# First normalisation in halves, statistics on TensorE, pre-activations on VectorE, later queries and keys ahead of the values

**Profiler page.** The page is one execution under the profiler, slowest core; times in us unless marked ns, Lnnn a source line. Parts: engine busy times, 40 slices in busy tenths (PEclk is TensorE's granted clock), DMA queues, the critical chain, the costliest instruction groups (busy, mean ns, idle before and its releaser), DMA issues.

```text
span 359.9 us, 4561 instructions; the slowest of 8 cores (356.8 to 359.9 us)
## 1 busy us (share of the span) xinstructions
PE 312.8 (87%) x1720; PEld 125.6 (35%) x1720; DVE 273.0 (76%) x404; ACT 196.2 (55%) x255; POOL 108.9 (30%) x97
## 2 busy tenths in 40 slices
PE   0458967999999998999899999789999999999960
PEld 0117323442332332232232333134355554644450
DVE  6977867779678676987989889754818776599954
ACT  3745430063454374666768777886552665598030
POOL 6804530022022022088702888165002010000005
PEclk9995898999999999999899999999989999999995
DMA  6918999100000894805952800000000000000004
GB/s 119 270 20 205 256 205 202 5 0 0 3 0 1 154 198 83 265 2 110 215 111 82 248 3 0 3 0 2 0 0 2 0 2 0 1 3 0 0 2 175
DMA packets 11942, 26.51 MB, mean 74 GB/s; under 512 B 6864, under 2 KB 8912, under 8 KB 10896
## 3 DMA queue, kind: packets, MB, share of 16 engines
q1 hardware_dynamic: 9328, 23.70, 28.5%
q10 hardware_dynamic: 2592, 2.52, 2.9%
HBM read 24.47 MB, written 1.70 MB: 73 GB/s over the span
## 4 chain that ended last, share of the span: by engine, by line
PE 48%; issue 20%; DMA 9%; ACT 9%; DVE 8%; SPq 2%; ACTq 2%; POOLq 1%; POOL 1%; DVEq 0%
PE acc L701 11%; PE ring L685 8%; DMA bias<-tab 6%; PE ring L635 6%; PE ring L748 5%; PE ring L667 4%; PE ring L655 4%; PE ring L768 3%; ACT zp L885 3%; ACT xn L923 3%; DMA bias<-L_conv_mlp_b 2%; PE acc L592 2%; DVE ring L1072 2%; ACTq L872 1%; POOLq L186 1%
## 5 line engine op out<-in xcount | busy, mean ns | idle before, releaser
L1072 DVE CUSTOM_DVE_ANT_1 ring<-ring,bias 128x1024 f32<-128x1024 f32 x64 | 77.6, 1239 | 11.9 <-PE ring L667 9.8
L885 ACT ACTIVATE zp<-zp 128x1024 f32<-128x1024 f32 x64 | 66.1, 1050 | 22.5 <-issue 10.3
L701 PE MATMUL acc<-zp,v 128*64 128x512 f32 x256 | 68.8, 620 | 2.6 <-ACT zp L885 2.6
L569 POOL TENSOR_TENSOR zp<-zp,bias 128x1024 f32<-128x1024 f32 x16 | 37.8, 2362 | 107.7 <-ACT zp L878 107.7
L1079 DVE TENSOR_TENSOR zp<-ring,bias 128x1024 f32<-128x1024 f32 x48 | 58.0, 1220 | 10.0 <-PE ring L685 8.9
L685 PE MATMUL ring<-qk 64*128 64x512 f16 x384 | 53.8, 382 | 0.5 <-DVE zp L1079 0.2
L667 PE MATMUL ring<-qk 64*128 64x512 f16 x128 | 35.5, 384 | 6.8 <-DVE cm L1072 2.4
L635 PE MATMUL ring<-xn,room 128*128 128x512 f16 x144 | 34.4, 387 | 0.6 <-DVE xn L373 0.6
L768 PE MATMUL ring<-xn,room 128*128 128x512 f16 x144 | 31.7, 379 | 0.0
L685 PEld LDWEIGHTS ring<-qk 64*128 64x128 f16 x384 | 17.1, 95 | 37.2 <-issue 12.5
L878 ACT ACTIVATE zp<-ring 128x1024 f32<-128x1024 f32 x16 | 16.4, 1022 | 18.7 <-PE ring L685 17.0
(11 more groups left out here) (149 smaller groups left out, 438.9 us busy)
## 6 DMA issues: line engine op xcount, KB each, us to landing
bias<-tab SPq DMA_DIRECT2D x14, 952.0 KB, 18.1
room<-L_ffn_W SPq DMA_DIRECT2D x2, 2304.0 KB, 10.5
bias<-tab ACTq DMA_DIRECT2D x2, 952.0 KB, 15.6
room<-L_conv_qkv_w SPq DMA_DIRECT2D x1, 1728.0 KB, 11.7
t<-x SPq DMA_DIRECT2D x3, 512.0 KB, 7.8
out<-t SPq DMA_DIRECT2D x4, 256.0 KB, 2.5
qk<-L_conv_proj_w SPq DMA_DIRECT2D x2, 288.0 KB, 5.1
out<-t ACTq DMA_DIRECT2D x2, 256.0 KB, 2.1
```

The lines of the kernel that those rows point to most:

```text
L569: nc.gpsimd.tensor_tensor(scores, scores, score_bias(u, j), ALU.add).then_inc(S["pool_added"], 1)
L701: last = nc.tensor.matmul(acc[SEAT * hh:SEAT * (hh + 1), f, :], v[:, j, 2 * p + hh, :], zp[:, (u * NT + j) % Z, hh, :], start=first, stop= ...
L885: nc.scalar.activation(probs(u, j), probs(u, j), ACT.Exp, scale=SCALE).then_inc(S["p_ready"], 1)
L1072: nc.vector.tensor_tensor_reduce(out=image(buf[:, :]), in0=image(buf[:, :]), in1=max_bias(u, hh, i), scale=1.0, scalar=-3.0e38, op0=ALU.ad ...
```

**Old kernel.**

| what | value |
|---|---|
| time, median of 3 (lowest to highest) | 361.31 us (360.42 to 361.47) |
| the profiled execution: its own time, and span of its slowest core | 361.72 us, 359.9 us |
| spans of the eight cores | 356.8 to 359.9 us |
| TensorE matmuls busy | 312.8 us, 87% of the span |
| VectorE busy | 273.0 us, 76% |
| ScalarE busy | 196.2 us, 55% |
| GpSimd busy | 108.9 us, 30% |
| DMA | 26.51 MB, mean 74 GB/s |
| mean granted TensorE clock | 0.960 of full speed |

**Task.**

```python
# layer 0, attention half
n = _ln_c(x)                                  # over the 384 channels of each position, eps 1e-6
qkv = (tokens(n) @ qkv_w + qkv_b)             # 8 heads of 48
attn = einsum(q * scale, k) + _relative_bias(...)
x = x + (softmax(attn) @ v) @ proj_w + proj_b

def _relative_bias(h, w, mlp_w1, mlp_b1, mlp_w2, mlp_b2):
    rel = (coords[:, None, :] - coords[None, :, :]) / denom      # 63 x 63 distinct offsets
    hidden = gelu(rel @ mlp_w1 + mlp_b1, approximate=False)      # 192 hidden
    return transpose(hidden @ mlp_w2 + mlp_b2, (2, 0, 1))        # 8 heads

# layer 0, feed-forward half (weights binarised by groups of rows, outputs scaled by a group maximum)
t = tokens(x)
x = t + bitlinear(gelu(bitlinear(_ln_t(t), W1, b1)), W2, b2)     # 384 -> 1536 -> 384
```

**Patch.** The statistics of the first normalisation: TensorE takes the means from the three channel blocks of the image and the variances from the three blocks of squares, where VectorE summed the blocks first. The first normalisation, its weights and its image are handled by half of the positions; the first three projection tiles take their first half in three passes (high weights, low weights, low image) before the second half is normalised. The pre-activations of the bias network are computed by VectorE alone, over 128 partitions in six pieces instead of 96 in eight that VectorE and GpSimd shared; the low weights move from GpSimd to VectorE. Part of the small loads goes to ScalarE's queue; the image comes in halves, the weights in parts. The first pair's bias is loaded from row 1024 of 3808 on first. TensorE runs 20 matmuls at its start whose results are not read. Queries and keys of the later pairs come before the values and scores of the first units in the list of steps, and the lists of all engines are new. At the end one shared piece of the output (GpSimd adds, ScalarE scales) instead of two.

```diff
-    qkh0.0 qkh1.0 qkh0.1 qk0.0 qk1.0 qk0.1 m0.0 m0.1 m0.2 m0.3 v0 m0.4 m0.5 m0.6 m0.7 v1 ct0 m1.0 m1.1 v2 s0.0 s0.1
-    s0.2 s0.3 m1.2 qkh1.1 m1.3 qk1.1 v3 m1.4 s0.4 m1.5 pv0.0 m1.6 m1.7 pv0.2 s0.5 pv0.1 ct1 s0.6 m2.0 qkh0.2 m2.1
...
+    ta0 ta1 mean0.0 ta2 tb0 ta3 mean0.1 var0.0 tb1 rstd0.0 qka0.0 qka1.0 qka0.1 qkb0.0 qkb1.0 qkb0.1 var0.1 qkc0.0
+    qkc1.0 rstd0.1 qkc0.1 qk0.0 qk1.0 qk0.1 qkh1.1 qk1.1 m0.0 qkh0.2 qk0.2 m0.1 v0 m0.2 m0.3 m0.4 v1 m0.5 qkh1.2
+    m0.6 qk1.2 qkh0.3 qk0.3 m0.7 qkh1.3 qk1.3 m1.0 v2 m1.1 ct0 m1.2 m1.3 m1.4 v3 s0.0 s0.1 s0.2 s0.3 s0.4 m1.5 pv0.0
...
-SHARED_OUTS = (2, 4)
-OWN_OUTS = (0, 1, 3, 5)
-FINISH = (("above", 0), ("above", 1), ("both", 2), ("above", 3), ("both", 4), ("above", 5), ("below", 0), ("below", 1),
-          ("below", 3), ("below", 5))
+SHARED_OUTS = (2,)
+OWN_OUTS = (0, 1, 3, 4, 5)
+FINISH = (("above", 0), ("above", 1), ("both", 2), ("above", 3), ("above", 4), ("above", 5), ("below", 0), ("below", 1),
...
-    def load_bias(eng, p, parts):
-        for r in parts:
-            src = bass.AP(tab.tensor, tab.offset + 2 * p * PTS + r * PITCH, [[1, WD], [PTS, 2], [1, ROW]])
-            eng.dma_start(bias[r * WD:(r + 1) * WD, p % 2, :, :], src).then_inc(bias_in[p], 16)
+    def load_bias(eng, p, first, end, done):
+        for r in range(RT):
+            src = bass.AP(tab.tensor, tab.offset + 2 * p * PTS + r * PITCH + first, [[1, WD], [PTS, 2], [1, end - first]])
+            eng.dma_start(bias[r * WD:(r + 1) * WD, p % 2, :, first:end], src).then_inc(done, 16)
+    def load_x(eng, f):
+        for k in range(KC):
+            eng.dma_start(t[:, k, half(f)], x_v[:, k, half(f)]).then_inc(x_in[f][k], 16)
...
-            for k in range(2):
-                sp.dma_start(w1c[:, k, :], mlp_w1[k].rearrange("(a p) -> p a", a=2)).then_inc(S["mlp_in"], 16)
-            sp.dma_start(b1c, mlp_b1.rearrange("(a p) -> p a", a=2)).then_inc(S["mlp_in"], 16)
+            sp.dma_start(w1c[:, 0, :], mlp_w1.rearrange("k n -> n k")[0:P]).then_inc(S["mlp_in"], 16)
+            sp.dma_start(b1c[:, 0:1], mlp_b1.rearrange("(n a) -> n a", a=1)[0:P]).then_inc(S["mlp_in"], 16)
+            for f in range(2):
+                load_x(sp, f)
+            wqkv = qkv_w.rearrange("(k p) n -> p k n", p=P)
             for k in range(KC):
-                sp.dma_start(t[:, k, :], x_v[:, k, :]).then_inc(x_in[k], 16)
+                sp.dma_start(wtmp[:, k, 0:2 * C], wqkv[:, k, 0:2 * C]).then_inc(wqkv_in[k], 16)
             sp.wait_ge(S["pads"], 2)
-            sp.dma_start(w2p[:, :, 0:HEADS], mlp_w2.rearrange("(a p) n -> p a n", a=2)).then_inc(S["mlp2_in"], 16)
             for c in range(RT):
                 sp.dma_start(b2c[c * 32:c * 32 + HEADS, :], mlp_b2.rearrange("(p a) -> p a", a=1))\
-                    .then_inc(S["mlp2_in"], 16)
-            sp.dma_start(wtmp, qkv_w.rearrange("(k p) n -> p k n", p=P)).then_inc(S["wqkv_in"], 16)
+                    .then_inc(S["b2_in"], 16)
+            sp.dma_start(wtmp[:, :, 2 * C:], wqkv[:, :, 2 * C:]).then_inc(S["wqkv_v_in"], 16)
...
             sp.wait_ge(S["tab_out"], 16 * RT)
-            load_bias(sp, 0, range(RT // 2))
-            load_bias(sp, 1, range(RT))
+            load_bias(sp, 0, HEAD_ROWS, ROW, bias_in[0])
+            load_bias(sp, 0, 0, HEAD_ROWS, bias_rest)
+            load_bias(sp, 1, 0, ROW, bias_in[1])
...
-        for c in range(1, TCH, 2):
-            pre_chunk(pool, nc.gpsimd, c)
...
+        for f in range(2):
+            remainder(pool, nc.gpsimd, 0, f, 0, "xl_pool")
         nc.gpsimd.memset(v[:, :, :, D:], 1.0).then_inc(S["ones"], 1)
...
-        def table_chunk(c):
-            pe.wait_ge(S["hid_ready"], c + 1)
-            g = 32 * (c % RT)
-            for a in range(2):
-                last = nc.tensor.matmul(acc[g:g + 32, c // RT, :], w2p[:, a, :], hid[c][:, a, :], start=a == 0,
-                                        stop=a == 1)
+        def table_first(n):
+            q = HIDDEN.index((0, n))
+            if n == 0:
+                pe.wait_ge(S["mlp2_in"], 48)
+            pe.wait_ge(S["hid_ready"], q + 1)
+            for e in range(2):
+                c = 2 * n + e
+                g = 32 * (c % RT)
+                nc.tensor.matmul(acc[g:g + 32, c // RT, :], w2p[:, 0, :], hid[q][:, half(e)], start=True, stop=False)
+        def table_rest(n):
+            q = HIDDEN.index((1, n))
+            pe.wait_ge(S["hid_ready"], q + 1)
+            for e in range(2):
+                for i in range(2):
+                    c = 4 * n + 2 * i + e
+                    g, of = 32 * (c % RT), seat(i)
+                    last = nc.tensor.matmul(acc[g:g + 32, c // RT, :], w2p[of, 1, :], hid[q][of, half(e)], start=False,
+                                            stop=True)
             last.then_inc(S["tab_made"], 1)
         def means(ln, f):
             buf, done = taken(pe, ("mean", ln, f))
-            pe.wait_ge(S["xs_ready"], (2 * ln + f + 1) * (KC - 1))
-            nc.tensor.matmul(buf[:, 0:HALF], mean_w[:, :], xs[ln][f], start=True, stop=True).then_inc(done, 1)
+            if ln == 0:
+                for k in range(KC):
+                    pe.wait_ge(x_in[f][k], 16)
+                    last = nc.tensor.matmul(buf[:, 0:HALF], mean_w[:, :], t[:, k, half(f)], start=k == 0, stop=k == KC - 1)
+                last.then_inc(done, 1)
+                return
+            pe.wait_ge(S["xs_ready"], (f + 1) * (KC - 1))
+            nc.tensor.matmul(buf[:, 0:HALF], mean_w[:, :], xs, start=True, stop=True).then_inc(done, 1)
         def variances(ln, f):
             buf, done = taken(pe, ("var", ln, f))
+            if ln == 1:
+                pe.wait_ge(S["sqs_ready"], (f + 1) * (KC - 1))
+            squares = range(1 if ln else KC)
+            for k in squares:
+                if ln == 0:
+                    pe.wait_ge(S["sq_ready"], f * KC + k + 1)
+                for i in range(HT2):
+                    at = f * HALF + i * P
+                    last = nc.tensor.matmul(buf[:, i:i + 1], sq[ln][:, k, at:at + P], mean_w[:, 0:1],
+                                            start=ln == 1 or k == i == 0,
+                                            stop=ln == 1 or (k, i) == (KC - 1, HT2 - 1))
             last.then_inc(done, 1)
...
+        def project_part(s, p, part):
+            buf, _ = taken(pe, ("qk", s, p)) if part == 0 else (tiles[PLACE["qk", s, p][0]], None)
+            at = (s * PAIRS + p) * P
+            for n, (w, x_s, k) in enumerate(terms):
+                if n // KC != part:
+                    continue
+                if (s, p, part) == (0, 0, 0):
+                    pe.wait_ge(S["wh_ready"], k + 1)
+                    pe.wait_ge(S["xh_ready"], k + 1)
+                elif (s, p, part) == (0, 0, 1):
+                    pe.wait_ge(S["wl_ready"], k + 1)
+                elif (s, p, part, k) == (0, 0, 2, 0):
+                    normalised(0, 0)
+                nc.tensor.matmul(buf[:, half(0)], w[:, k, at:at + P], xn[:, x_s, k, half(0)],
+                                 start=n == 0, stop=n == len(terms) - 1)
...
-        pe.wait_ge(S["consts"], 3)
-        pe.wait_ge(S["mlp2_in"], 16 * (RT + 1))
-        for c in range(TCH):
-            table_chunk(c)
-        for f in range(2):
-            means(0, f)
-        for f in range(2):
-            variances(0, f)
-        pe.wait_ge(S["masks"], 4)
-        for f in range(2):
-            spread_rstd(0, f)
+        pe.wait_ge(S["consts"], 1)
+        keep_clock(WARM)
...
...
+        with nc.allow_non_contiguous_dma(reason="network weights by partition"):
+            for i in range(2):
+                act.dma_start(w1c[seat(i), 1, :], mlp_w1.rearrange("k n -> n k")[P:MLP]).then_inc(mlpb_in, 16)
+                act.dma_start(b1c[seat(i), 1:2], mlp_b1.rearrange("(n a) -> n a", a=1)[P:MLP]).then_inc(mlpb_in, 16)
+            act.wait_ge(S["pads"], 2)
+            act.dma_start(w2p[:, 0, 0:HEADS], mlp_w2[0:P]).then_inc(S["mlp2_in"], 16)
+            for i in range(2):
+                act.dma_start(w2p[seat(i), 1, 0:HEADS], mlp_w2[P:MLP]).then_inc(S["mlp2_in"], 16)
+        def hidden_out(q):
+            act.wait_ge(S["pre_ready"], q + 1)
+            nc.scalar.activation(hid[q], pre[q].rearrange("p y x -> p (y x)"), ACT.Gelu).then_inc(S["hid_ready"], 1)
+        for q in range(len(HIDDEN) - 1):
+            hidden_out(q)
+        for k in range(KC):
+            square(0, 0, k)
+        hidden_out(len(HIDDEN) - 1)
+        act.wait_ge(S["consts"], 3)
+        deviation(0, 0)
+        def high_weights(k, a):
+            src, high, _ = weight_views(k, a)
+            nc.scalar.activation(high, src, ACT.Copy, scale=WS).then_inc(S["wh_ready"], 1)
+        for k in range(KC):
+            act.wait_ge(wqkv_in[k], 16)
+            high_weights(k, 0)
+        for k in range(KC):
+            high_part(0, 0, k)
+        for k in range(KC):
+            square(0, 1, k)
+        deviation(0, 1)
+        for k in range(KC):
+            high_part(0, 1, k)
```

(152 more changed lines are left out.)

153 lines of the change are left out of this document (64 added, 89 removed).

**After the run.** The edit cost 4.1% of the run time.

| | before | after |
|---|---|---|
| time, median (lowest to highest), us | 361.3 (360.42 to 361.47) | 375.83 (374.91 to 376.41) |
| spans of the eight cores in the profiled execution, us | 356.8 to 359.9 | 366.2 to 374.6 |
| the profiled execution's own time, us | 361.72 | 376.41 |

The changed kernel takes 1.041 times as long, with an interval of 1.0393 to 1.0428. The cores have drawn apart: 3.1 us from the first to the last before, 8.4 us now. One execution of the kernel before, and two of the last experiment, in which part of the chip had a lower clock and which took longer, are left out of these times.

A forecast was written before the change was run, and what follows sets the result against it. TensorE was taken to bound the middle, a chain of small steps the start. 361.3 - 11 (start) - 4 (idle time filled) - 1.5 (end) + 4 (middle) = 348.8 us; predicted 349 us, 341 to 356 in 8 cases of 10.

The forecast's parts named there:

- The largest term of the sum: Start of the kernel: small loads out from behind the image and projections started by halves, 11 us gained.
- The table's matmuls start at about 8 us: Start, TensorE: the table's first matmul, at 14.35 us before, comes at about 8 us with small loads not behind the image.
- First projection at 24 us, third tile done near 38 us, 11 us gained: Start, TensorE: first projection at about 24 us instead of 35.65, third tile near 38 instead of 49.4: 11 us gained.
- The bias table leaves VectorE at about 22 us and lands near 41 us: Start: attention bias table still leaves VectorE at about 22 us; its first-needed part, a quarter smaller, lands near 41 us.
- The later projections fill 4 us of TensorE's idle time: 50 to 65 us: later pairs' projections fill TensorE's idle time beside VectorE's row maxima, 4 us gained.
- The end gains 1.5 us: End: one GpSimd addition of 2.68 us leaves the path, VectorE gets one operation more, 1.5 us gained.
- The middle gives back 4 us: Middle, with projections gone: VectorE, ScalarE and late loads of bias tables limit TensorE more often, 4 us lost.
- The way to the other side: Start: fp32 mean matmuls delay first reciprocal deviation to about 30 us, and bias table; middle loses 8 us: about 364, slower 0.07.

The follow-up runs named there:

- the last experiment: Changed kernel with late loads ahead of the table's store, bias network's small loads ahead of the image, half the third and fourth pair's bias loaded: 362.67 and 363.24 us.
- both moves of loads: Changed kernel with the late loads ahead of the table's store and the bias network's small loads ahead of the image on SyncE's queue: 368.71 us, ratio 1.0185.

**Why the prediction was wrong.**

I forecast 349 us, 12 us faster; the kernel became 14.5 us slower (375.83 against 361.31 us). Two steps failed. The largest term of the sum, 11 us gained at the start, never came: with the new start, but with the small loads of the bias network ahead of the image and the order of the kernel before from the first row maximum on, the kernel took 363.71 us, 1.0049 times the kernel before. And the sum has no price for three small transfers: the small loads of the bias network, which the change puts beside the image; the late biases, which stand behind the bias tables and are now needed early; and row maxima sent to the queries, now during the load of the third pair's bias. Waiting for them is the main cause of the loss.

This is shown by taking the waits away in steps. With the small loads of the bias network put ahead of the image, the time went from 375.83 to 371.68 us; with the three late biases also put ahead of the bias tables, to 368.71 us; with, beside both, only half of the third and fourth pair's bias loaded, to about 363 us. That is 4.1, 3.0 and 5.8 us, 12.9 of the 14.5 us. The last step shortens a load that the kernel before has too, and that kernel was not run so; 5.8 us is the most that it can stand for. From the other side, with all bias loads whole: going back to the old order from the first row maximum on, in which nothing waits early for the late biases and the maxima go out after the third pair's bias has landed, gave 8.0 us (371.68 to 363.71 us).

Step by step:

- *The table's matmuls start at about 8 us, since its loads no longer queue behind the image.* Wrong. They began at 14.19 us, as before. Issued from another queue, the loads did not queue behind the image but travelled beside it, and the last of them took 8.3 us where 2.5 us were measured once they went ahead of it; then the table began at 8.05 to 9.53 us. The Trainium skill says in "DMA: Bandwidth & Descriptors", section "Issuing engines are not separate DMA queues", that transfers issued by different engines run on the same DMA engines and interleave; the trace agrees by the 8.3 and 2.5 us.
- *First projection at 24 us, third tile done near 38 us, 11 us gained.* Wrong: 33.3 and about 53 us. With both moves of loads the first projection still begins near 28 us and the third tile is copied out at 50.7 us on the slowest core, against 49.5 us in the kernel before. I had left out that halves put the second half's variance on TensorE behind the first half's projections, with waits for the deviation and the normalisation after it, and that the first projections run at a granted clock of 0.55 and 0.86 on the two cores compared (30 to 35 us) after TensorE's idle time: 7.2 and 6.1 us for 18 matmuls instead of 4.06. These two are seen in the traces; no run takes either away. The start in halves gained nothing that any run shows.
- *The bias table leaves VectorE at about 22 us and lands near 41 us.* Wrong, for the most part as the first step's consequence: it left at 30.5 us on the slowest core, and the first row maximum ran at 59.56 us, against 50.54 us. With the small loads first it left at 24.2 to 25.5 us, still later than forecast: VectorE's new list sets the first reciprocal deviation between the two parts of the table, and the second part followed the first by 2.0 to 2.9 us.
- *The later projections fill 4 us of TensorE's idle time.* The idle stretches at 50 and 60 us were filled, 5.00 of 5 us busy. But the list that brought the projections there also set an addition on ScalarE ahead of their copies, and that addition waits for biases that are queued behind the bias tables and land at 77.5 us: 14.7 us of ScalarE's time, 3.5 us of TensorE's, and a granted clock of 0.83 from 80 to 100 us after it. I read the lists for TensorE only. Putting those loads first gave 3.0 us beside the other move of loads; alone it gave 1.8 us, which is not clear of noise.
- *The end gains 1.5 us.* Right in kind, mis-sized: 0.65 us, since VectorE, one operation longer, now ends last. Its additions end 8.3 us after the matmul that spreads the last maximum, where GpSimd's ended 9.0 us after it.
- *The middle gives back 4 us.* Right in kind, and too small. I had VectorE, ScalarE and the late bias loads as its limit; it was a small transfer beside such a load. The projections spread over the middle were what TensorE did while the third pair's bias came in: 7.6 of the 23 us from 118 to 141 us, with TensorE 22.3 us busy; the maxima for the queries were sent when the load had landed, and were there 2.3 us later. In the new order there are no projections in that load (133 to 156 us), the same maxima are sent during it, and the second of their two copies took 9.6 us: TensorE was busy 14.53 of 20 us from 140 on. With half of the bytes the load had landed when the maxima were sent; they were there within 2.3 us again, and the time fell by 5.8 us.
- *The way to the other side, at 7%: matmuls for the means hold back the first deviation to about 30 us and the table with it, the middle starves, 364 us.* The late table and the starved middle came, and the deviation's 30 us too (29.65 us); the reason did not. With the small loads first the same matmuls for the means stand in the same place, and the table left VectorE at 24.2 to 25.5 us. The time was 12 us beyond this way's, which has no price for the waits either.

Left open: the remaining 1.6 us, and what makes the spread between cores (8.4 us). The small loads alone do not: with them first, the table's first matmul began within 1.5 us on all cores, and the spans still lay 8.8 us apart. In the kernel with both moves of loads, the stretch from the first projection to the second half's first took 15.13 us on a core with a granted clock of 0.55 from 30 to 35 us and 12.36 us on one with 0.86.

**What to carry to other kernels.**

Before moving work, ask of each transfer what stands ahead of it on its queue and what else is in flight, and of each step in every engine's list which transfer it waits for: three waits for a few KB cost up to 12.9 us here. Work that looks out of place in a full stretch may be what covers a load; taking it away uncovers the load, and all that is sent while it lasts. A small transfer that much depends on goes ahead of the large ones or after them, not beside them.

**What the runs showed of the hardware that was not expected.**

- A load of 2 KB beside the stream of the image took 8.3 us from issue to landing, and 2.5 us ahead of it. The second of two copies of 1 KB from SBUF to SBUF, sent while the third pair's bias was loading, took 8.1 to 9.6 us on the chain, on every core of the four kernels with the new order and whole bias loads; sent after that load had landed, both copies were there 2.3 us after the first was issued (kernel before).
- SyncE's issue of 1.5 KB behind 7.6 MB of bias tables on its queue took 31.96 us by itself (the last of the late biases, from 43.85 us on; 32.39 us in the kernel before), and the data landed 33.61 us after the issue began.
- How long the small loads of the bias network took differed from core to core: the table's first matmul began between 10.81 and 17.08 us on the eight cores of one execution of the changed kernel.
- 18 projection matmuls of 512 columns took 6.13 us on one core and 7.24 us on another of the same execution, and 4.06 us later: the granted clock from 30 to 35 us was 0.86 on the first and 0.55 on the second, after the same 1.53 us of waiting ahead of them.
